# Graph attention on one core: products of two key blocks in every second slot, and one mask product moved from TensorE to ScalarE

## The edit

Slots now alternate. `attend` does nothing in even slots and the products of two key blocks in odd ones, and stands ahead of `quad`. In odd slots the mask of unit 1 is copied by ScalarE instead of multiplied by TensorE; in even slots the mask of unit 0 is copied by VectorE, one slot ahead (`seed_ahead`), instead of by ScalarE. The buffer y is doubled, the sums come one slot later, and projections, transposes, layer norm and the orders of VectorE, ScalarE and GpSimd are placed anew.

```diff
-    JOBS = ("v0", "q1", "k1", "o0", "v1", "o1", "q0", "k0")
-    JOB_OF = (1, 1, 1, -1, 1, -1, 2, 2)
+    JOBS = ("k0", "v0", "q1", "o0", "k1", "v1", "q0", "o1")
+    JOB_OF = (1, 1, 1, -1, 1, 1, 2, -1)
...
-    H_AT = 3
-    SUMS_BEHIND = 5
-    MATRIX_MASKS = (1, 3)
+    H_AT = (0, 4)
+    SUMS_BEHIND = 6
+    MATRIX_MASKS = ((1, 3), (3,))
...
-        y = sb("y", [P, TT, D])
+        y = [sb(f"y{i}", [P, TT, D]) for i in range(2)]
...
         def by_matrix(q):
 
-            return q % G in MATRIX_MASKS or q < 2 or q // G >= SLOTS * B - MAX_AHEAD
+            s, j = divmod(q, G)
+            return j in MATRIX_MASKS[s % 2] or q < 2 or s >= SLOTS * B - MAX_AHEAD
+
+        def by_vector(q):
+
+            return not by_matrix(q) and q % G == 0 and q // G % 2 == 0
...
             def attend(s):
-                n, k = divmod(s - PV_BEHIND, TT)
-                if not has_group(n):
+
+                n, last = divmod(s - PV_BEHIND, TT)
+                if not has_group(n) or last % 2 == 0:
                     return
                 b, g = divmod(n, DT)
-                wait(pe, probs_ready, (n * TT + k + 1) * G)
-                if k == 0:
+                wait(pe, probs_ready, (n * TT + last + 1) * G)
+                if last == 1:
...
-                for j in range(G):
-                    h = g * G + j
-                    mm = pe.matmul(ps_attn[j * HD:(j + 1) * HD, :], v_sb[b % 2][:, k, h * HD:(h + 1) * HD],
-                                   probsT[k][:, j, :], start=(k == 0), stop=(k == TT - 1))
-                mm.then_inc(attn_done, 1)
+                for k in (last - 1, last):
+                    for j in range(G):
+                        h = g * G + j
+                        mm = pe.matmul(ps_attn[j * HD:(j + 1) * HD, :], v_sb[b % 2][:, k, h * HD:(h + 1) * HD],
+                                       probsT[k][:, j, :], start=(k == 0), stop=(k == TT - 1))
+                mm.then_inc(attn_done, 2)
...
             for s in range(FIRST_SLOT, LAST_SLOT):
+                attend(s)
                 quad(s)
-                attend(s)
                 add_up(s)
...
+            def seed_ahead(s):
+
+                q = s * G
+                if not 0 <= q < GROUPS * TT * G or not by_vector(q):
+                    return
+                wait(dve, probs_ready, bank_user(q) + 1)
+                dve.tensor_scalar(bank_of(q)[:, :], maskT[:, q // G % TT, :].bitcast(fp32), MASK_SCALE, None,
+                                  ALU.mult).then_inc(seeded_ahead, 1)
...
                 maximum(s, 0)
                 maximum(s, 1)
+                if n is not None:
+                    turn_sums(n)
+                    invert(n)
+                    normalize(n)
+                    low_maxima(s)
                 maximum(s, 2)
+                maximum(s, 3)
                 if n is None:
                     low_maxima(s)
-                    maximum(s, 3)
-                else:
-                    turn_sums(n)
-                    maximum(s, 3)
-                    invert(n)
-                    normalize(n)
                 low_h(s)
+                seed_ahead(s + 1)
                 layer_norm(s)
...
                 take_v(s)
+                exponential(s - 1, 3)
                 seed(s, 0)
-                exponential(s - 1, 3)
+                seed(s, 1)
...
                 exponential(s, 0)
                 seed(s, 2)
                 exponential(s, 1)
-                take_maxima(s)
                 high_h(s)
                 exponential(s, 2)
+                take_maxima(s)
```

More of the change, by code:

```diff
@@ L38, in gnn_attention @@
     FIRST_SLOT = -9
-    LAST_SLOT = SLOTS * B + 2
-    JOBS = ("v0", "q1", "k1", "o0", "v1", "o1", "q0", "k0")
-    JOB_OF = (1, 1, 1, -1, 1, -1, 2, 2)
-    FIRST_JOBS = {-8: ("q0", 0), -7: ("k0", 0), -6: ("q1", 0), -5: ("k1", 0), -4: ("v0", 0), -3: ("v1", 0), -2: (None, 0),
-                  -1: ("q0", 1), 0: ("k0", 1), 1: ("v0", 1), 2: ("q1", 1), 3: ("k1", 1)}
-    BIAS_SLOT = 5
-    H_AT = 3
-    SUMS_BEHIND = 5
-    MATRIX_MASKS = (1, 3)
+    LAST_SLOT = SLOTS * B + 3
+    JOBS = ("k0", "v0", "q1", "o0", "k1", "v1", "q0", "o1")
+    JOB_OF = (1, 1, 1, -1, 1, 1, 2, -1)
+    FIRST_JOBS = {-8: "q0", -7: "k0", -6: "q1", -5: "k1", -4: "v0", -3: "v1"}
+    BIAS_SLOT = 3
+    H_AT = (0, 4)
+    SUMS_BEHIND = 6
+    MATRIX_MASKS = ((1, 3), (3,))
     WARM_UP = 40
@@ L161, in gnn_attention @@
         seeded = sem("seeded")
+        seeded_ahead = sem("seeded_ahead")
         scores_done = sem("scores_done")
@@ L187, in job_at @@
             if s in FIRST_JOBS:
-                return FIRST_JOBS[s]
+                return FIRST_JOBS[s], 0
             b, f = divmod(s, SLOTS)
@@ L191, in job_at @@
             b += JOB_OF[f]
-            if s < 0 or not has(b) or (j[0] == "o" and b == B - 1):
+            if s < -2 or not has(b) or (j[0] == "o" and b == B - 1):
                 return None, 0
@@ L221, in by_matrix @@
         def by_matrix(q):
-            return q % G in MATRIX_MASKS or q < 2 or q // G >= SLOTS * B - MAX_AHEAD
+            s, j = divmod(q, G)
+            return j in MATRIX_MASKS[s % 2] or q < 2 or s >= SLOTS * B - MAX_AHEAD
+        def by_vector(q):
+            return not by_matrix(q) and q % G == 0 and q // G % 2 == 0
         def seeds(q):
-            return sum(not by_matrix(i) for i in range(q + 1))
+            return sum(not by_matrix(i) and by_vector(i) == by_vector(q) for i in range(q + 1))
         def group_summed(s):
@@ L237, in halves_h @@
                 return [(0, d) for d in range(DT)]
[L238 to L241, removed]
+            for b, slots in ((1, (-4, -3)), (2, (3, 4))):
+                if s in slots:
+                    return [(b, slots.index(s))]
+            b, f = s // SLOTS + 2, s % SLOTS
+            return [(b, H_AT.index(f))] if f in H_AT and has(b) and b > 2 else []
         def h_bank(b, d):
@@ L249, in stats_slots @@
                 return [None, [-8] * TT, [-1, -1, 0, 0], [1, 1, 2, 2]][b]
-            return [SLOTS * (b - 4) + i for i in (6, 7, 7, 8)]
+            return [SLOTS * (b - 4) + i for i in (3, 5, 5, 7)]
         def norm_slots(b):
@@ L255, in norm_slots @@
                 return [None, [-6, -6, -5, -5], [1, 1, 2, 2]][b]
-            return [SLOTS * (b - 3) + i for i in (6, 6, 7, 8)]
+            return [SLOTS * (b - 3) + i for i in (6, 6, 7, 7)]
         def tiles_at(s, slots):
@@ L331, in load_residual @@
             def load_residual(b):
-                wait(sp, stored, 32 * b)
-                sp.dma_start(y[:, :, :], x_tiles[b]).then_inc(res_loaded, 16)
+                wait(sp, stored, 32 * (b - 1))
+                sp.dma_start(y[b % 2][:, :, :], x_tiles[b]).then_inc(res_loaded, 16)
             def store(b, n):
@@ L337, in store @@
                 tiles = slice(2 * n, 2 * n + 2)
-                sp.dma_start(out_tiles[b][:, tiles, :], y[:, tiles, :]).then_inc(stored, 16)
+                sp.dma_start(out_tiles[b][:, tiles, :], y[b % 2][:, tiles, :]).then_inc(stored, 16)
             load_x(1)
@@ L348, in _ @@
                     load_x(b + 4)
+                if has(b - 2):
+                    store(b - 2, 1)
                 stack_maxima(2 * b + 1)
+                load_residual(b)
                 if has(b + 1):
@@ L355, in _ @@
                     stack_maxima(2 * b + 2)
-                if has(b - 1):
-                    store(b - 1, 1)
-                load_residual(b)
+            store(B - 2, 1)
             for n in range(DT):
@@ L361, in _ @@
                 tiles = slice(2 * n, 2 * n + 2)
-                sp.dma_start(out_tiles[B - 1][:, tiles, :], y[:, tiles, :]).then_inc(stored, 16)
+                sp.dma_start(out_tiles[B - 1][:, tiles, :], y[(B - 1) % 2][:, tiles, :]).then_inc(stored, 16)
             sp.wait_ge(stored, 32 * B)
@@ L420, in residual @@
                 pool.wait_ge(c_ready, 1)
-                pool.tensor_tensor(y[:, :, :], y[:, :, :],
+                pool.tensor_tensor(y[b % 2][:, :, :], y[b % 2][:, :, :],
                                    c_row[:, :].unsqueeze(1).to_broadcast([P, TT, D]), ALU.add).then_inc(res_ready, 1)
@@ L427, in _ @@
                 b, g = divmod(n, DT)
-                if g == 0 and has(b - 1):
-                    residual(b - 1)
                 if g == 1 and has(b + 3):
@@ L435, in _ @@
                         add(n, k, j)
+                    if k == 1 and g == 0 and has(b - 1):
+                        residual(b - 1)
             residual(B - 1)
@@ L476, in guest @@
                     wait(pe, max_taken, maxima(s, j))
+                elif s > 0:
+                    pe.wait_ge(max_taken, GROUPS * TT * G)
             def attend(s):
-                n, k = divmod(s - PV_BEHIND, TT)
-                if not has_group(n):
+                n, last = divmod(s - PV_BEHIND, TT)
+                if not has_group(n) or last % 2 == 0:
                     return
                 b, g = divmod(n, DT)
-                wait(pe, probs_ready, (n * TT + k + 1) * G)
```

(45 more changed lines are left out.)

## The computation

```python
h = jnp.maximum(_layernorm(x, axis=-1), 0.0)
q = (h @ Wq + bq).reshape(b, n, H, HD)          # H = 8, HD = 32
k = (h @ Wk + bk).reshape(b, n, H, HD)
v = (h @ Wv + bv).reshape(b, n, H, HD)
scores = jnp.einsum('bqhd,bkhd->bhqk', q, k) / jnp.sqrt(jnp.float32(HD))
scores = scores + (1.0 - adj)[None, None, :, :] * -1000000000.0
attn = jax.nn.softmax(scores, axis=-1)
out = jnp.einsum('bhqk,bkhd->bqhd', attn, v).reshape(b, n, d)
return x + out @ Wo + bo
```

## Baseline

| quantity | before |
|---|---|
| median of 3 runs | 695.9 us (694.4 to 699.85) |
| the profiled execution | 696.77 us, span 695.0 us |
| PE (TensorE) busy | 667.0 us, 96% |
| POOL (GpSimd) busy | 554.2 us, 80% |
| DVE (VectorE) busy | 526.7 us, 76% |
| ACT (ScalarE) busy | 520.7 us, 75% |
| share of PE in the chain that ended last | 80% |
| granted TensorE clock, mean | 0.99 |

### One profiled run, no edit

One profiled execution on the slowest core, in us unless ns is written; L12 is line 12 of the kernel. 1 busy time (PEld: TensorE's weight loads), 2 busy tenths in 40 slices (PEclk: granted clock), 3 DMA queues, 4 the chain that ended last, 5 costly groups with the idle time before them and its releaser, 6 DMA issues.

```text
span 695.0 us, 13138 instructions
## 1 busy us (share of the span) xinstructions
PE 667.0 (96%) x3833; PEld 383.1 (55%) x3833; DVE 526.7 (76%) x1449; ACT 520.7 (75%) x988; POOL 554.2 (80%) x531
## 2 busy tenths in 40 slices
PE   7778999999999999999999999999999999999798
PEld 6555455565555655565555656555555555555254
DVE  3887887878778787878878787887878777777612
ACT  4339887878788787878878788887878888676752
POOL 4219888888888888998888899888888988687882
PEclk9989999999999999999999999999999999999999
DMA  7434244644425464452546444253644424354502
GB/s 219 122 92 103 78 105 99 168 108 108 121 67 151 107 169 109 111 130 65 149 97 169 108 119 120 89 136 91 167 109 130 105 69 99 92 136 108 138 17 75
DMA packets 61061, 79.11 MB, mean 114 GB/s; under 512 B 9152, under 2 KB 35904, under 8 KB 60992
## 3 DMA queue, kind: packets, MB, share of 16 engines
q1 hardware_dynamic: 60992, 78.29, 43.6%
HBM read 19.01 MB, written 8.39 MB: 39 GB/s over the span
## 4 chain that ended last, share of the span: by engine, by line
PE 80%; issue 5%; ACT 5%; DVE 4%; SPq 2%; POOL 2%; DMA 2%; ACTq 0%; POOLq 0%
PE ps_attn L493 16%; PE ps_prob L544 14%; PE ps_job L594 9%; PE ps_max L469 8%; PE ps_job L611 7%; PE ps_prob L540 7%; PE ps_job L604 6%; PE ps_max L544 4%; PE ps_max L506 4%; DVE masked_out L685 3%; PE ps_max L564 2%; ACT probsT L840 2%; SPq L319 1%; POOL sums L416 1%; ACT ps_max L853 1%
## 5 line engine op out<-in xcount | busy, mean ns | idle before, releaser
L685 DVE CUSTOM_DVE_ANT_0 masked_out<-ps_max,mask 128x512 f32<-128x512 f32 x512 | 325.2, 682 | 29.1 <-PE ps_max L469 29.1
L416 POOL TENSOR_TENSOR sums<-sums,probsT 128x512 f32<-128x512 f32 x248 | 310.1, 1289 | 0.0
L840 ACT ACTIVATE probsT<-ps_prob 128x512 f32<-128x512 f32 x384 | 227.5, 594 | 103.7 <-PE ps_prob L544 101.3
L416 POOL TENSOR_TENSOR sums<-probsT 128x512 f32<-128x512 f32 x128 | 161.0, 1288 | 79.0 <-ACT probsT L840 79.0
L544 PE MATMUL ps_prob<-stacks 98*128 98x512 f32 x384 | 164.4, 428 | 2.9 <-ACT ps_prob L853 2.7
L493 PE MATMUL ps_attn<-probsT,v_sb 128*32 128x512 f32 x1024 | 136.3, 604 | 0.5 <-ACT probsT L840 0.5
L544 PEld LDWEIGHTS ps_prob<-stacks 98*128 98x128 f32 x384 | 72.2, 188 | 111.9 <-issue 63.9
L540 PE MATMUL ps_prob<-maskT,mask_diag 128*128 128x512 f32 x263 | 116.0, 441 | 0.0
L840 ACT ACTIVATE probsT<-ps_max 128x512 f32<-128x512 f32 x128 | 76.6, 599 | 11.5 <-PE ps_max L544 4.4
L469 PE MATMUL ps_max<-parts 32*128 32x512 f32 x512 | 68.8, 499 | 5.1 <-ACT parts L868 0.9
L853 ACT ACTIVATE ps_max<-maskT 128x512 f32<-128x512 f32 x122 | 72.7, 596 | 0.0
(11 more groups left out here) (112 smaller groups left out, 901.5 us busy)
## 6 DMA issues: line engine op xcount, KB each, us to landing
stacks<-parts SPq DMA_DIRECT2D x384, 128.0 KB, 2.4
y<-in_x_dram SPq DMA_DIRECT2D x16, 512.0 KB, 4.0
out_dram<-y SPq DMA_DIRECT2D x32, 256.0 KB, 2.5
x_in<-in_x_dram SPq DMA_DIRECT2D x15, 512.0 KB, 3.8
adj_raw<-in_adj_dram SPq DMA_DIRECT2D x1, 1024.0 KB, 8.1
stacks<-max_rows SPq DMA_DIRECT2D x64, 8.0 KB, 1.9
x_in<-in_x_dram SPq DMA_DIRECT2D x4, 128.0 KB, 2.1
wq_raw<-in_L_gnn_Wq_dram SPq DMA_DIRECT2D x1, 256.0 KB, 3.7
```

What stands on the lines that cost most here:

```text
L416: pool.tensor_tensor(sums[g][:, j, :], first, probsT[k][:, j, :], ALU.add).then_inc(added, 1)
L685: dve.tensor_tensor_reduce(masked_out[i % 2][:, :], ps_max[j][:, :], mask[:, t, :], 1.0, -3e38, ALU.add, ALU.max, row_max[n % DT][:, j, t: ...
L840: act.activation(probsT[k][:, j, :], bank_of(q)[:, :], ACT.Exp).then_inc(probs_ready, 1)
```

## Forecast, written ahead of the run

The prediction took TensorE to bound the kernel; mask product and fill and drain together saved 0.77 us of 10.0 us per two slots, about 49 us. About 60% of it, 30 us, gave 666 us, range 648 to 684 us.

## Measured

Run time went up by 5.9%.

The changed kernel takes 736.2 us (median of 4 runs, 733.64 to 743.14) against 695.8 us before: 1.059 times as long, with a 95% interval of 1.050 to 1.067. The change made the kernel slower by 40 us; the forecast was 666 us.

A forecast was written before the change was run, and what follows sets the result against it.

The forecast's parts named there:

- That TensorE bounds the kernel, and what is taken from it lies on the path: In the repeating stretch TensorE is busy 197 of 200 us, so what goes from it lies on that path.
- 0.54 us of fill and drain saved for each two slots: One batch of sixteen probability-value products instead of two of eight pays 0.54 us of fill and drain once in two slots.
- The mask product: One mask product goes from TensorE in every odd slot; successive 512-column products start 0.23 us apart.
- I take about 60% of the 49 us: Of about 49 us saved on TensorE over 64 pairs of slots, 30 us was likeliest to arrive.
- The way to the other side that the prediction named: Even slot's first unit awaits VectorE's mask copy, about 1 us bubble per pair, about 710 us; over 1% slower: 0.06.

## Afterwards

### Why the prediction was wrong

The step that failed: the prediction took all work that goes from TensorE to be time that goes from the path, and put at nothing the wait that this work covered. The main cause of the slower kernel is that wait: the products of probabilities and values were not only work of TensorE, they were also the time in which VectorE answered. In the kernel before, 1.00 us of products lay between the rough scores (`quad`) and the sums over the partitions (`add_up`), which may write bank 3 only when VectorE has taken the first maximum out of it, 1.4 us after `quad`. The change moved the products into odd slots and ahead of `quad`, and left the sums in even slots right behind it. TensorE now stands still for 0.98 us at the end of one group and 1.62 us at the end of the other, 2.60 us in most batches and about 36 us in all. With that one dependence taken away and all else as changed, the kernel took 698.8 us instead of 736.2 us, against 695.3 us before: this wait, with what follows it, is 37 of the 40 us. The exchange of sums and products alone, in the kernel before, cost 27 us (one run).

**That TensorE bounds the kernel, and what is taken from it lies on the path: right before, not after.** TensorE was busy for 197 of 200 us before and for 186 after. A saving counts only while the engine stays full, and the change emptied it.

**0.54 us of fill and drain saved for each two slots: mis-sized.** The prediction took 0.23 us, the pace of whole 512-column products one after another, for a round of four products side by side and read the rest of 1.00 us as overhead paid once for a batch of eight. The changed trace has 1.85 us for sixteen, so eight more cost 0.85 us: a round costs 0.43 us, and the overhead saved is 0.15 us, about 10 us in all instead of 35. The Trainium skill, page "TensorE: Matmul & The Clock Gate", section "Single matmul latency", puts a fixed 398 cycles at 2.4 GHz, 0.17 us, beside the columns of a lone bf16 matmul. The 0.15 us measured here between batches of fp32 products are of that size, but no run shows a lone product, nor that the two are the same thing. The error was to take the pace of one kind of product for another: those at 0.23 us are fp32r in the kernel and use the whole array, these are fp32 and run four side by side, and which of the two makes the difference was not tested. The trace before already showed four fp32r products side by side, the rough scores (`quad`), holding the next instruction back by 0.43 us.

**The mask product: right, and more than forecast.** Four mask products fewer in a batch saved 1.31 us where 0.92 us were expected. With the products of probabilities and values (0.54 us) TensorE has 1.85 us a batch less to do, about 30 us in all instead of 49.

**"I take about 60% of the 49 us": wrong, and not only through the one wait.** With the dependence of the sums on the first maximum taken away a batch takes 40.65 us, against 40.17 us in most batches before and 40.43 us on average, so that even then nothing of the 30 us arrives. The exact scores take 0.98 us a batch more than before (10.13 against 9.15 us, from start to start) and the projections 1.38 us (13.60 against 12.22). Part of it is seen in the changed kernel: in slots 3 and 7 the third unit (one head's exact scores) starts 0.67 us after the projection's part ahead of it, where 0.24 us is the interval without a wait, for ScalarE's copy of the mask comes late in the short odd slots. In slots 0 and 4 the projection starts 0.56 us after the first unit instead of 0.34 us, for VectorE's addition that frees its bank. How the rest divides between ScalarE's and VectorE's copies was not tested.

**The way to the other side that the prediction named: the right kind, the wrong place.** It had the even slot's first unit wait for VectorE's copy of the mask, queued behind four maxima, and 710 us. That copy came in time: unit 0 starts 0.43 us after `quad`. The wait for VectorE stood one instruction earlier, at the sums, and the diff showed it: `attend` moved from between `quad` and `add_up`, and `add_up` waits for bank 3's maximum.

**What the forecast did not have: the clock, and the chain behind the wait.** Behind the longer of the two waits TensorE's granted clock fell in 8 of 12 batches; such a slot takes 9.6 us instead of 8.1 us, some 12 us in this execution. With the sums put two units later in TensorE's order no fall is left in the slots that repeat, and 9 us came back in all (727.3 us). The wait itself only moved on: the sums, two transposes, a reciprocal and the normalization of VectorE have to end before the next group's first products, which now stand at the very start of the next slot; these products then started 0.10 us after the normalization ended, having waited half a microsecond.

### What to carry to other kernels

Work that is moved on a full engine leaves a hole where it stood: before moving it, list which waits of its old neighbours it covered, and how long each of them takes from its start (here 1.4 us for a maximum that had to free a bank). A wait at the end of a chain is not removed by covering its first link; the next instruction that needs the chain's end inherits it, and only a broken dependence shows what the chain costs. An engine's rate for one kind of product is not a price for another, when the trace has a batch of that other kind with its own start and end.

### What the runs showed of the hardware

The granted clock of TensorE fell after a wait of 1.55 us that the trace shows as idle time, and in most batches, not in all. The windows of the changed kernel around one fall (busy us of TensorE, weight loads, VectorE, ScalarE and GpSimd, granted clock, DMA):

```profile
340.90:342.90 2.00, 0.49 (x5) 0.17 (x4) 1.93 (x8) 1.57 (x3) 2.00 (x3) 1.00 0.00 0
342.90:346.90 4.00, 3.96 (x14) 1.94 (x15) 2.41 (x6) 1.09 (x2) 1.75 (x2) 0.57 0.00 0
346.90:350.50 3.60, 3.60 (x25) 1.48 (x23) 2.48 (x7) 3.39 (x8) 3.48 (x4) 1.00 0.02 5
```

A clock of 0.57 is close to the lower of the two levels, 1.2 of 2.4 GHz. It comes after the standstill, when TensorE is busy again. The waits of 0.9 us in slot 2 were followed by no fall in this execution, and with VectorE's statistics put into other slots, which cut the longer wait to 0.9 us, none was left between 60 us and the end of the work at 730 us.

The releaser that a profile infers can be the wrong engine where an instruction waits for two: GpSimd's additions were named for the sums in slot 6, 7.7 us after they had ended, and GpSimd leads the chain that ended last, in the page's shares of the changed kernel:

```profile
POOL 47%; issue 41%; PE 5%; DVE 3%; ACT 1%; SPq 1%; DMA 1%; POOLq 0%
```

It does not set the start of the sums: taking two statistics out of VectorE's queue moved them 0.65 us forward.
